# Graph network on 50,000 nodes: level-weight products moved behind the first layer, 26 late half tiles in place of 20, 22 gather buffers in place of 16

### Which function is being tuned?

```python
# first network: two convolutions with self loops, then sigmoid
h = gcn_conv(x, W1, b1, src, dst); h = gcn_conv(h, W2, b2, src, dst)
x = layernorm(x + sigmoid(h))
node_embed = x
for l in range(4):
    m = x @ weight[l]
    agg = segment_sum(m[src], dst)
    gi, gh = agg @ w_ih.T + b_ih, x @ w_hh.T + b_hh
    r, z = sigmoid(i_r + h_r), sigmoid(i_z + h_z)
    n = tanh(i_n + r * h_n)
    x = (1 - z) * n + z * x
out = layernorm((x + node_embed) + node_embed)
```

### What does the change do?

- The last entry of IDLE goes from 8 to 14: 26 units (13 tiles) are done in the edge stage, 36 tiles get all four steps in the dense stage. The batches of the last normalisation take up to 20 blocks in place of 16, and begin with other sizes.
- Three more tensors, of two halves each, join the ring of gather buffers: 22 in place of 16.
- The first four units' loads are issued at the end of pass D-1 of the dense stage, and no more after its last pass.
- At the start, PE waits for five weight loads in place of ten; the five bias loads go through ScalarE's queue, the load of the second tile stands behind those of the edges, and the products of gw and w_ih (wlT), with their copies, come behind the first tile's layer. The edges' degrees are worked out ahead of the first tile's sum. ScalarE runs a small sigmoid first and turns its first tile ahead of the wait for W12.

```diff
-    IDLE = (4, 4, 4, 8)
+    IDLE = (4, 4, 4, 14)
...
-        xsE = [b[:, s * JE:(s + 1) * JE, :] for b in (xs, xd, zD, mTr, xTr, xdd, hTr0, hTr1) for s in range(2)]
+        xsE = [b[:, s * JE:(s + 1) * JE, :] for b in (xs, xd, zD, mTr, xTr, xdd, hTr0, hTr1, aggr1, rSr1, zSr1)
+               for s in range(2)]
...
-        for l, sizes in ((None, [4, 4, 4, 4, 4]), (LEVELS - 1, [4, 4, 4, 4, 4, 3, 2])):
+        for l, sizes in ((None, [4, 4, 4, 5, 5, 4]), (LEVELS - 1, [5, 5, 5, 5, 3, 2])):
...
-        BLOCKS = 4 * JE
+        BLOCKS = 5 * JE
...
             load_x(0)
-            load_x(1)
-            with nc.allow_non_contiguous_dma(reason="bias columns, once"):
-                sp.dma_start(b1c, b1.rearrange("(c p) -> p c", p=P)).then_inc(s_wload, 16)
...
                 if 1 <= d <= D:
                     store_rows(d, 3)
+                if d == D - 1:
+                    for u in range(4):
+                        load_unit(u)
...
-            for u in range(4):
-                load_unit(u)
...
+                    elif n >= 18:
+                        pool.wait_ge(h_ready, DENSE)
+                    elif n >= 16:
+                        pool.wait_ge(aggT_filled, NC)
                     elif n >= 12:
 
                         pool.wait_ge(t_filled[2], D)
...
             pe.wait_ge(s_const, 2)
-            pe.wait_ge(s_wload, 16 * 10)
+            pe.wait_ge(s_wload, 16 * 5)
...
+            pe.wait_ge(ld_xr[0], 16)
+            turn(MU, xr[0], JD, xt_filled)
             pe.wait_ge(s_prep_cp, 1)
...
-            for l, to in enumerate((U[0][:, 0:3 * P], U[0][:, 512:512 + 3 * P], U[1][:, 0:3 * P], U[1][:, 512:512 + 3 * P])):
-                ins = nc.tensor.matmul(to, gwT[:, l, :], wiT[:, :], start=True, stop=True)
             ins.then_inc(s_prep_pe, 1)
...
+            pe.wait_ge(ld_xr[1], 16)
+            pe.wait_ge(u_ready, 1)
+            turn(MU, xr[1], JD, xt_filled)
+            pe.wait_ge(s_prep_cp, 2)
+            for l, to in enumerate((U[0][:, 0:3 * P], U[0][:, 512:512 + 3 * P], U[1][:, 0:3 * P], U[1][:, 512:512 + 3 * P])):
+                ins = nc.tensor.matmul(to, gwT[:, l, :], wiT[:, :], start=True, stop=True)
+            ins.then_inc(s_prep_pe, 1)
...
+            act.wait_ge(s_const, 1)
+            nc.scalar.activation(table[:, :], mhalf[:, 0:1], ACT.Sigmoid)
+            turned(0)
             act.wait_ge(s_wready, 1)
-            turned(0)
...
             edges_runs()
             edges_carried()
+            edges_degrees()
             u(0)
             stats1(0)
             aggr(ln1, 0, JD, nmr_P, 0)
-            edges_degrees()
             edges_columns()
+            dve.wait_ge(s_prep_pe, 3)
+            for l, of in enumerate((U[0][:, 0:3 * P], U[0][:, 512:512 + 3 * P], U[1][:, 0:3 * P], U[1][:, 512:512 + 3 * P])):
+                ins = V.tensor_copy(wlT[:, l, :], of)
+            ins.then_inc(s_prep_cp, 1)
```

More of the change, by code:

```diff
@@ L141, in gcn_resnorm_ggnn_resnorm @@
         mhalf = sb("mhalf", [P, P])
+        table = sb("table", [P, 1])
         W12 = sb("W12", [P, P])
@@ L226, in gcn_resnorm_ggnn_resnorm @@
         zDr, xdr, z0, xn0 = zs, xd, zD, xdd
-        mTr, xTr, hTr0, hTr1 = [b[:, :].rearrange("p (j f) -> p j f", j=JC) for b in (mT, xT, hT[0], hT[1])]
-        xsE = [b[:, s * JE:(s + 1) * JE, :] for b in (xs, xd, zD, mTr, xTr, xdd, hTr0, hTr1) for s in range(2)]
+        mTr, xTr, hTr0, hTr1, aggr1, rSr1, zSr1 = [b[:, :].rearrange("p (j f) -> p j f", j=JC)
+                                                   for b in (mT, xT, hT[0], hT[1], agg[1], rS[1], zS[1])]
+        xsE = [b[:, s * JE:(s + 1) * JE, :] for b in (xs, xd, zD, mTr, xTr, xdd, hTr0, hTr1, aggr1, rSr1, zSr1)
+               for s in range(2)]
         RING = len(xsE)
@@ L286, in gcn_resnorm_ggnn_resnorm @@
         s_wload = sem("s_wload")
+        s_bload = sem("s_bload")
         s_pads = sem("s_pads")
@@ L469, in store_out, with load_unit @@
                 sp.dma_start(node_rows(out, e), vO[e % 3][:, :, :]).then_inc(st_out[e % 3], 16)
+            def load_unit(u):
+                e = KEPT + u // 2
+                n = stage(e + 1, 3)
+                sp.wait_ge(st_stg[n % 2], staged_by(n))
+                if u >= 4:
+                    sp.wait_ge(me_filled, AT[None, u - 4] + 1)
+                else:
+                    sp.wait_ge(u_ready, D)
+                if u >= len(vU):
+                    p = u - len(vU)
+                    sp.wait_ge(st_unit[p % 4], 16 * (p // 4 + 1))
+                elif u < 2:
+                    sp.wait_ge(xn_ready, D)
+                elif u < 4:
+                    sp.wait_ge(st_xn, 16 * D)
+                    sp.wait_ge(x1_filled, D)
+                elif u < 6:
+                    sp.wait_ge(v_ready, KEPT)
+                elif u < 12:
+                    a = u // 2 - 3
+                    sp.wait_ge(st_out[a], 16 * ((KEPT + 2 - a) // 3))
+                else:
+                    sp.wait_ge(st_stg[1], 16 * (STAGED // 2))
+                sp.dma_start(x3U[u % 4][:, :, :], unit_rows(tx[3], u)).then_inc(ld_unit[u % 4], 16)
+                sp.dma_start(vU[u % len(vU)][:, :, :], unit_rows(tx[0], u)).then_inc(ld_unit[u % 4], 16)
             sp.dma_start(W1s, W1[:, :]).then_inc(s_wload, 16)
@@ L495, in _ @@
                          recfill.rearrange("p n c -> p (n c)")).then_inc(s_recinit, 16)
+            load_x(1)
             sp.wait_ge(s_cont, 1)
@@ L830, in _ @@
             for c in range(2):
-                nc.tensor.matmul(MG[:, 256:257], W2s[:, c, :], b1c[:, c:c + 1], start=c == 0, stop=c == 1)
-            for l, to in enumerate((U[0][:, 0:3 * P], U[0][:, 512:512 + 3 * P], U[1][:, 0:3 * P], U[1][:, 512:512 + 3 * P])):
-                ins = nc.tensor.matmul(to, gwT[:, l, :], wiT[:, :], start=True, stop=True)
+                ins = nc.tensor.matmul(MG[:, 256:257], W2s[:, c, :], b1c[:, c:c + 1], start=c == 0, stop=c == 1)
             ins.then_inc(s_prep_pe, 1)
-            pe.wait_ge(ld_xr[0], 16)
-            turn(MU, xr[0], JD, xt_filled)
             pe.wait_ge(s_wready, 1)
@@ L842, in _ @@
             first_layer(zmm_filled)
+            pe.wait_ge(s_car_pe, 1)
+            nc.tensor.matmul(MG[0:1, 0:NT], runF[:, P - 1:P], ident[0:NT, 0:NT], start=True, stop=True).then_inc(s_car_pe, 1)
+            pe.wait_ge(s_car_pe, 3)
+            nc.tensor.matmul(MG[0:NT, 512:513], carF[0:1, 0:NT], one[0:1, 0:1], start=True, stop=True).then_inc(s_car_pe, 1)
             pe.wait_ge(sig_ready, 1)
             back(MU, xT, JD, sb_filled)
[L845 to L851, removed]
             pe.wait_ge(s_col_pe, 1)
@@ L923, in _ @@
             for d in range(KEPT + 1):
+                if d == 0:
+                    pe.wait_ge(s_prep_cp, 3)
                 if d < D:
@@ L1283, in norm_g @@
                     ins.then_inc(xn0_ready, 1)
+            with nc.allow_non_contiguous_dma(reason="bias columns, once"):
+                act.dma_start(b1c, b1.rearrange("(c p) -> p c", p=P)).then_inc(s_bload, 16)
+                act.dma_start(b2c[:, :], b2.rearrange("(p a) -> p a", a=1)).then_inc(s_bload, 16)
+                act.dma_start(b3[:, 0, :], b_ih.rearrange("(c p) -> p c", p=P)).then_inc(s_bload, 16)
+                act.dma_start(b3[:, 1, :], b_hh.rearrange("(c p) -> p c", p=P)).then_inc(s_bload, 16)
+            act.dma_start(b2_bc[:, :], b2.rearrange("(a f) -> a f", a=1).broadcast_to([P, P])).then_inc(s_bload, 16)
+            act.wait_ge(s_const, 1)
+            nc.scalar.activation(table[:, :], mhalf[:, 0:1], ACT.Sigmoid)
+            turned(0)
             act.wait_ge(s_wready, 1)
-            turned(0)
             sig(0)
@@ L1497, in _ @@
             V.memset(prevR[0:1, 0:1], -1).then_inc(s_pads, 1)
[L1498 to L1501, removed]
             dve.wait_ge(s_prep_pe, 1)
             V.tensor_copy(W1T.rearrange("p c f -> p (c f)"), U[0][:, 0:2 * P])
+            dve.wait_ge(s_bload, 16 * 5)
+            V.tensor_copy(b1f[:, 0, :], b1c[:, 0:1].broadcast_to([P, P]))
+            V.tensor_copy(b1f[:, 1, :], b1c[:, 1:2].broadcast_to([P, P])).then_inc(s_prep_cp, 1)
+            V.tensor_tensor(brz[:, 0:2], b3[:, 0, 0:2], b3[:, 1, 0:2], ALU.add)
             V.tensor_copy(wiT[:, :], U[0][:, 4 * P:7 * P])
@@ L1508, in _ @@
             V.tensor_copy(W12[:, :], MG[:, 0:P])
-            for l, of in enumerate((U[0][:, 0:3 * P], U[0][:, 512:512 + 3 * P], U[1][:, 0:3 * P], U[1][:, 512:512 + 3 * P])):
-                V.tensor_copy(wlT[:, l, :], of)
             chain(V.tensor_copy(c_bc[:, :], MG[:, 512:512 + P]))
```

### What did one profiled run look like?

How to read it: one execution, slowest core, us unless ns; L and a number is a source line. 1 busy time by engine, 2 the same in 40 slices (tenths; PEclk the granted TensorE clock), 3 DMA queues, 4 the chain that set the end, 5 groups by cost and what they waited for, 6 DMA issues and landing times. The chain is left out here.

```text
span 2440.5 us, 28541 instructions
## 1 busy us (share of the span) xinstructions
PE 2196.6 (90%) x8278; PEld 1192.3 (49%) x8278; DVE 1995.5 (82%) x3967; ACT 1663.6 (68%) x2540; POOL 1376.1 (56%) x1237
## 2 busy tenths in 40 slices
PE   4888999989999999999999989887999999998980
PEld 3444555545555555555555545444554544544440
DVE  3577789878899999999999978766778778789990
ACT  2567877867877888888888887764445445446661
POOL 2788888887871344444444333227707727727776
PEclk8899999999999999999999999998999999999995
DMA  4223545445453444444444443323323333334321
GB/s 123 74 92 123 166 135 180 157 154 161 145 176 133 154 147 156 155 154 154 153 151 152 145 150 124 115 99 110 104 80 85 97 93 98 95 116 111 89 75 40
DMA packets 218988, 306.35 MB, mean 126 GB/s; under 512 B 29284, under 2 KB 157018, under 8 KB 218578
## 3 DMA queue, kind: packets, MB, share of 16 engines
q1 hardware_dynamic: 187474, 254.16, 31.5%
q0 software_dynamic: 31360, 50.38, 8.1%
HBM read 125.35 MB, written 180.36 MB: 125 GB/s over the span
## 5 line engine op out<-in xcount | busy, mean ns | idle before, releaser
L810 PE MATMUL pU<-hT,whT 128*128 128x512 f32 x1644 | 779.2, 608 | 68.1 <-ACT zS L1172 57.7
L810 PEld LDWEIGHTS pU<-hT,whT 128*128 128x128 f32 x1644 | 296.4, 193 | 381.8 <-issue 322.6
L1172 ACT ACTIVATE rS<-pU,brz 128x1024 f32<-128x1024 f32 (+2 forms) x306 | 288.4, 942 | 174.7 <-PE pU L1143 93.6
L1172 ACT ACTIVATE zS<-pU,brz 128x1024 f32<-128x1024 f32 (+2 forms) x306 | 285.9, 934 | 41.8 <-PE pU L810 27.6
L627 POOL TENSOR_SCALAR rsP<-agP 128x16 f32<-128x16 f32 (+1 forms) x49 | 43.7, 891 | 439.6 <-DVE agP L1526 406.5
L1544 DVE SCALAR_TENSOR_TENSOR rS<-pU,b,rS 128x1024 f32<-128x1024 f32 x186 | 236.9, 1274 | 53.8 <-PE pU L810 27.0
L810 PE MATMUL pU<-x1T,whT 128*128 128x512 f32 x588 | 272.3, 593 | 0.0
L1560 DVE TENSOR_TENSOR dS<-dS,zS 128x1024 f32<-128x1024 f32 x186 | 226.4, 1217 | 22.2 <-ACT zS L1172 7.5
L1553 DVE TENSOR_TENSOR dS<-hT,rS 128x1024 f32<-128x1024 f32 x137 | 166.9, 1218 | 93.4 <-ACT rS L1185 92.9
L1185 ACT ACTIVATE rS<-rS,b 128x1024 f32<-128x1024 f32 x186 | 212.8, 1144 | 44.6 <-DVE rS L1544 43.5
L1459 ACT ACTIVATE rS<-rS,b 128x512 f32<-128x512 f32 (+1 forms) x120 | 85.8, 715 | 227.6 <-DVE rS L1942 193.2
(11 more groups left out here) (228 smaller groups left out, 4397.6 us busy)
## 6 DMA issues: line engine op xcount, KB each, us to landing
tx<-stg SPq DMA_DIRECT2D x147, 512.0 KB, 2.8
xr<-in_x_dram SPq DMA_DIRECT2D x49, 512.0 KB, 3.8
tx<-xn SPq DMA_DIRECT2D x49, 512.0 KB, 3.0
xf<-tx SPq DMA_DIRECT2D x39, 512.0 KB
out_dram<-vO SPq DMA_DIRECT2D x39, 512.0 KB, 5.2
tx<-stg SPq DMA_DIRECT2D x72, 256.0 KB, 2.4
xd_d<-hE SPq DMA_DIRECT2D x12, 512.0 KB, 5.2
tz<-zs SPq DMA_DIRECT2D x12, 512.0 KB, 3.2
```

The costliest lines, as they stand in the source:

```text
L810: ins = nc.tensor.matmul(to[:, b * 512:(b + 1) * 512], whT[:, c * P:(c + 1) * P], h[:, b * 512:(b + 1) * 512], start=True, stop=True)
L1172: return nc.scalar.activation(to, of, ACT.Sigmoid, bias=bias)
```

### How fast was the old version?

| | before |
|---|---|
| time, median of 3 | 2441.9 us (2440.61 to 2442.49) |
| profiled execution: time, span | 2442.28 us, 2440.5 us |
| PE, DVE, ACT, POOL busy | 90%, 82%, 68%, 56% |
| chain that ended last, costliest line | POOL out_dram L750, 4% |
| first gather of level 3 issued by POOL | 2174.81 us |
| the 98 scatters: first and last issue | 2302.29 us, 2430.04 us |
| stretch 2200 to 2240 us: PE, DVE, POOL busy | 36.19, 37.76, 30.75 us of 40 |
| stretch 2380 to 2410 us: PE, DVE, POOL busy | 0.00, 1.97, 22.99 us of 30 |

### Faster or slower?

Run time stayed within half a per cent, down by 0.35%.

| | before | after |
|---|---|---|
| median | 2442.73 us | 2433.57 us |
| profiled span | 2440.5 us | 2432.3 us |

The ratio is 0.9965, 95% interval 0.9952 to 0.9979: 0.35% faster. One of the six runs of the kernel before took 2590.8 us; it is in the median of the table and left out of the ratio.

The account below looks back on a forecast made before the run. The prediction took GpSimd's queue of level 3 gathers and 98 scatters to set the end, with some slack. Dense stage, handover, start and units summed as 2441.9 - 10 - 8 - 7 + 21 = 2438 us, range 2427 to 2451.

Parts of the forecast that it names:

- The hidden cost of the units: Edge stage: six more units cost 35 us before level 3, larger batches 5 more; of these 40 us, 21 stay.
- 19 us of slack: Level 3: items would end at 2421 against 2440.5 us for GpSimd's queue, so 19 of 40 us are hidden.
- The number of blocks left: ScalarE's last long run in level 3: larger batches leave 30 blocks in place of 26, 5 us more.
- The dense stage: Dense stage: three tiles lose their fourth step, passing every 27.7 us in place of 31.1; 10 us less.
- 27.7 us for a tile without a fourth step: Dense stage: pass time read from 1425.66 to 1536.53 us, against 31.1 us for tiles with that step.
- The start: Start: VectorE's 7.4 us wait and its copies move into later idle time, PE awaits five loads; 7 us less.
- The loss behind the start: Behind the start: no term; hot clock or GpSimd's transfers named only as a wait that could swallow gains.
- The handover: Dense stage to first unit: loads issued half a pair earlier remove TensorE's 8.24 us idle; 8 us less.
- The buffers: Gather ring: 22 buffers bring little, since the gathers are no longer what ends last; no size given.
- The strongest way to the other side: Whole kernel: start and handover gains swallowed, units cost all 40 us with little slack; 2452 us; chance of slower 0.22.
- 10 us behind the last issue: Kernel's end: 10 us follow the last scatter's issue, added to 34 us for 26 blocks to reach 2421 us.

### Why the forecast held, and which of its terms were off

**The main cause.** The kernel is 0.35% faster (2442.7 to 2433.6 us) because the new start, the earlier unit loads and the three tiles without their fourth step bring 28 us forward by the first unit, and the six more late units take 21.7 us back in level 3. By the same points in the two traces: the start gives 8.9 us net of a loss behind it, the dense stage's last tiles 12.2 us, the earlier unit loads 6.8 us, levels 0 to 2 another 2.0 us; between the first gather of level 3 and the end it takes 287.4 us after and 265.7 us before, 21.7 us more. Together -8.2 us, the difference of the spans. With everything changed but 20 units and the old batches in place of 26 units and batches of five the kernel took 2424.9 us: the six units with their batches are a loss of about 9 us, and what makes the change a gain is its start and its handover. With the old start put back alone it took 2446.3 us, with the late loads put back alone 2444.3 us; neither is a gain.

**The sum.** The forecast was 4 us less, 9 us were measured, both by the medians. The direction and the shape (a shorter front, a longer part behind it) were right. Against the forecast terms of 7, 10 and 8 us less and 21 more, the traces have 8.9, 12.2, 6.8 and 21.7, and 2.0 us in levels 0 to 2 that had no term. That the start's 7 us look nearly right is luck: its gain is 11 to 14 us, and some 5 us are lost behind it.

**The hidden cost of the units.** The forecast was that GpSimd's queue (98 gathers, then 98 scatters, one after the other) set the end before and had 19 us of slack against the items, the units and groups of edges that the other engines work on, so that of 40 us of added item time 21 would be seen. That was the right step, in its parts too: the items came 34.7 us later, counted from the first gather (forecast 35), and four blocks more cost some 5 us. With 20 units the queue took 265.7 us in the kernel before and also with the rest of the change; with 22 units 265.4 us, and the time fell to 2420.2 us, since what two units and a batch more take, 15 us, is less than the slack; with 26 it is 287.4 us, and the scatters wait 26.2 us for normalised rows where they waited 0.6 us. The sign of the units' cost depends on who ends last, and that changes between 22 and 26 units.

**The number of blocks left.** The forecast laid the 30 blocks that remain when ScalarE starts its last long run, in place of 26, to the larger batches. The number was right (24 and 6 in ScalarE's last runs), and so was the time that hangs on it: 50.2 us from that run to the end, forecast 49. With the batches of level 3 alone put back the kernel took 2437.9 us, no faster, and 30 blocks were still left, since a batch of five among the units is enough to put the normalisation one item back. Six batches of level 3 in place of seven save the items 2.3 us in the traces. Batches of at most four with 26 units were not run, so how the 9 us are shared between the units and their batches is not shown; four blocks at 1.29 us each are 5 us of it by estimate, less what more batches would cost.

**The dense stage, slightly mis-sized.** Forecast 10 us, measured 12.2. Of these 10.8 us belong to the three tiles: with 20 units and the rest of the change the stretch from tile 38 to the last took 317.5 us, with 26 units 306.7 us. The other 1.4 us (318.9 us before) came with another part, which was not found. The forecast's 27.7 us for a tile without a fourth step was an average that held two passes of 28.25 and 28.65 us, in which the fourth steps of the tiles ahead are still being finished; alone such tiles pass every 27.2 and 26.7 us in turns.

**The start, mis-sized.** The forecast took VectorE's wait of 7.4 us for the products of the level weights as the gain: 7 us. PE begins at 9.42 instead of 12.43 us, the first layer's weights are copied at 14.54 instead of 24.58, and the first tile's sum comes 10.9 us earlier (22.60 instead of 33.49). The second comes 14.5 us earlier in this trace, 9.0 to 10.8 us in the five other traces with the new start, where TensorE's granted clock in between was 0.65 or 0.66 and not 0.79. At tile 38 8.9 us are seen, but the missing 5.6 us are no cost of the start: with the old start put back the stretch from tile 2 to tile 38 took 1223.6 us as well, against 1218.1 us in the kernel before, and that kernel came 13.6 us later at tile 38 than the changed one. By the medians the old start costs 0.46% or 11 us. So the start is worth 11 to 14 us, and some 5 us are lost behind it with the rest of the change.

**The loss behind the start.** The forecast had no term for it and named TensorE's clock and GpSimd's transfers only as a danger. The traces show the clock in a small measure, behind a longer wait for GpSimd; whether its transfers make that wait is not shown. In the pass from tile 8 to tile 9 ScalarE waits 4.05 us for factors that GpSimd works out between its transfers, where it waited 1.46 us; TensorE stands still for 5.15 us in place of 2.57, its granted clock is 0.91 in that pass and not 1.00, and the pass takes 38.9 us in place of 33.3. A pause of 5.15 to 5.38 us and a clock of 0.91 in this pass stand in the traces of all seven kernels but the one before, also in that with the old start and in that with 20 units. What sets it off stays open.

**The handover.** Forecast 8 us, the whole of TensorE's wait for the first unit's loads. Measured 6.8 us: in the place of the 8.24 us stands a wait of 1.39 us for ScalarE. With the loads put back behind the dense stage the wait was there again (8.76 us) and the kernel took 2444.3 us, against 2435.7 us of the kernel run beside it, which had the early loads and 16 gather buffers.

**The buffers.** That 22 buffers bring little held: with 16 the ratio to the kernel before was 0.9968, with 22 it was 0.9965.

**The strongest way to the other side**, that the gains of start and handover are swallowed behind them and the units cost all 40 us, did not come: with the old start the kernel was slower by 11 us, with the late loads by 8.5 us, and the slack hid its 18 us. Its time of 2452 us doesn't follow from its terms: the dense stage's 10 us less and 40 more give 2472 us, and about 2453 us only if the slack still hides 19. Either lies above the range that was given, 2427 to 2451.

**What a GpSimd row shows.** The last scatter's interval ends at 2422.88 us (2421.90 and 0.98) and the span at 2432.3 us: 9.4 us lie behind the last row of the queue. The Trainium skill, page "Perfetto Trace Analysis", section "DMA Instruction — SWDGE (GPSIMD)", says that such an interval ends when the descriptors are made and not when the data has moved; the trace agrees, as the DMA engines still move data at 19 GB/s in the 2.1 us behind the interval. In the last 7.3 us of the span they move nothing. The forecast's 10 us behind the last issue hold both.

### What carries over to other kernels?

When work is moved behind another engine's queue, compare the two chains to their ends: the queue's length from its first entry, and the time of the last item with what the queue must still do after it. The gap is what may be moved for nothing; here it was 18 to 19 us, and two units of 6 us each with one batch more were hidden in it entirely, while of six with their larger batches more than half of the cost was seen. Time two neighbouring sizes, since the cost has a kink, and undo each part by itself: a change that wins as a whole can hold a part that loses 9 us. And compare the granted clock wherever the same work takes another time: here a longer pause of TensorE and the lower clock behind it made one tile 5.5 us longer.

### What did the runs show of the hardware?

- GpSimd's queue of indirect transfers kept the same length in three kernels, 265.7, 265.7 and 265.4 us from the first gather to the end of the span, for 98 gathers and 98 scatters, though the work of the other engines beside it was shifted by two units. Where it waits for nothing, it needs its time and no more.
- From the fourth to the tenth tile it takes 210.4 us in the kernel before and 216.9 to 217.9 us in the profiled executions of the seven others, though no step of these tiles was edited. In the pass from tile 8 to 9 TensorE paused for 2.57 us before and kept a granted clock of 1.00, the higher of its two levels (2.4 GHz); in the others it paused for 5.15 to 5.38 us, the granted clock fell to 0.50, the lower level (1.2 GHz), after it, and the mean of the pass was 0.91.
- Each batch that is normalised between two items costs two table loads of ScalarE. Timeline of ACT after:

```profile
2171.41 0.67 ACT L1180 ACTIVATE zS<-pU,brz 128x512 f32<-128x512 f32 x1
2172.09 1.28 ACT L1456 ACT_TABLE_LOAD   x1
2173.39 0.22 ACT L1456 ACTIVATE sdE<-agE 128x20 f32<-128x20 f32 x1
2173.62 1.28 ACT L1180 ACT_TABLE_LOAD   x1
2174.92 0.69 ACT L1180 ACTIVATE rS<-pU,brz 128x512 f32<-128x512 f32 x1
```

The two loads and the square root between them stand in the way for 2.8 us (2172.09 to 2174.92), and one batch more cost 2.3 us at the end of the items. The Trainium skill, page "ScalarE: Activation LUTs", section "What ACT_TABLE_LOAD costs", gives about 1283 ns for the load, which the trace bears out, and a drain of about 1380 ns with it, which the trace does not show: the load starts 0.01 us behind the activation ahead of it, and the next one 0.02 us behind the load, so by this trace a switch costs 1.30 us.
